# Sliding-window scores in blocks of one batch and two heads, with scale, maximum and sums inside ScalarE's exponentials, in a transformer layer on one core

### Which function is being tuned?

```python
q = rms(rope((x @ w_qc @ w_qup).reshape(b, t, 16, 128)), q_norm_w)
k = rope(rms(x @ w_k, k_norm_w)); v = x @ w_v
sws = where(mask, q @ k.T / sqrt(128), -inf)            # per sequence and head
p = softmax(concat([sws, sink_logit], -1))[..., :t]     # one extra logit per head
attn = p @ v + sparse_out                               # sparse_out: compressed block 0
o = einsum(attn in 4 groups of 4 heads, group_w) @ final_w
x = layernorm(x + o)
x = layernorm(x + x * scan(decay, ctx * ctx))
gate, pick = top 2 of 8 of softmax(x @ gate_w.T), rescaled to sum 1
y = sum over the 2 picked e of gate * (silu(x @ w1g[e].T) * (x @ w1u[e].T)) @ w2[e].T
y += sigmoid(x @ shared_gate) * shared_ffn(x)
out = layernorm(x + y)
```

### What does the change do?

- Scores: each product now takes the queries of two heads of one sequence against that sequence's 64 keys, so a unit has 128x512 scores, none of the wrong sequence, and the two units in flight have a bank each. For this ScalarE's copy of the turned queries sorts them by sequence.
- Softmax: VectorE takes the maximum of the raw scores; ScalarE does eight exponentials of 128x64 that read PSUM, with scale, bias and the sum of the row inside. VectorE's scaling and sum, and GpSimd's subtraction, go. VectorE moves the sums of squares to the new layout with four small operations.
- The copy of the turned probabilities goes from ScalarE to VectorE.
- Product with the values: eight of 64x64 outputs in place of four of 128x128. The sparse row is added in VectorE's copy of the result (two operations in place of four), and its product in `final` goes.
- Slot tiles: the down product is plain fp32, from unsplit operands; the split of `hT` and of the down weights goes.
- End: the picked rows come in four loads of two tiles in place of two loads of six and two; GpSimd's powers are for two tiles at a time.

The core of the diff:

```diff
             def exp(u):
-                act.wait_ge(s_sub, 2 * (u + 1))
+                act.wait_ge(s_max, 2 * (u + 1))
...
                 nc.scalar.activation(sk_sb[:, u % 2], sk_sb[:, u % 2], ACT.Exp).then_inc(s_exp, 1)
-                nc.scalar.activation(s_sb[:, u % 2], s_sb[:, u % 2], ACT.Exp).then_inc(s_exp, 1)
+                for k in range(HALF):
+                    i = nc.scalar.activation(s_sb[:, u % 2, k],
+                                             ps_s[:, (u % 2) * CHUNK + k * SEQ:(u % 2) * CHUNK + (k + 1) * SEQ], ACT.Exp,
+                                             bias=nm_sb[:, u % 2, k:k + 1], scale=q_r[:, u % 2, k:k + 1],
+                                             accum_out=l_sb[:, u % 2, k:k + 1])
+                i.then_inc(s_exp, 1)
...
             def scores(u):
-                if u >= 1:
-                    pe.wait_ge(s_s1, 2 * u)
...
+                t, c0 = u // 2, (u % 2) * CHUNK
+                if u >= 2:
+                    pe.wait_ge(s_exp, 2 * (u - 1))
...
-                for b in range(2):
-                    mm(ps_s[:, b * 512:(b + 1) * 512], idb_sb[:], mask_sb[:], start=True, stop=False,
-                       skip_group_check=True)
-                    pe.wait_ge(s_qT, 2 * u + b + 1)
-                    for h in range(4 * b, 4 * b + 4):
-                        i = mm(ps_s[:, h * P:(h + 1) * P], qT[:, u % 2, h * P:(h + 1) * P], kT[:, tok(u // 2)],
-                               start=False, stop=h == 4 * b + 3, skip_group_check=True)
+                mm(ps_s[:, c0:c0 + CHUNK], idb_sb[:], mask_sb[:], start=True, stop=False, skip_group_check=True)
+                for pr in range(4):
+                    pe.wait_ge(s_qT, 2 * u + pr // 2 + 1)
+                    for b in range(2):
+                        k0, keys = c0 + (4 * b + pr) * SEQ, t * P + b * SEQ
+                        i = mm(ps_s[:, k0:k0 + SEQ], qT[:, u % 2, b * 512 + pr * P:b * 512 + (pr + 1) * P], kT[:, keys:keys + SEQ],
+                               start=False, stop=pr == 3 and b == 1, skip_group_check=True)
...
             def down_e(i, at_w):
...
-                    mm(dst, th, e_hi[0:HALF_MOE, cols], start=a == 0, stop=False)
-                    mm(dst, tl, e_hi[0:HALF_MOE, cols], start=False, stop=False)
-                    j = mm(dst, th, e_lo[0:HALF_MOE, cols], start=False, stop=a == 1)
+                    j = mm(dst, hT[:, i % 2, a * P:(a + 1) * P], e_raw[0:HALF_MOE, cols], start=a == 0, stop=a == 1)
...
+            def blocks(u):
+                dve.wait_ge(s_q_ss, HALF * (u + 1))
+                for b in range(2):
+                    for hp in range(2):
+                        heads = q_ss[b * 64:b * 64 + 64, u % 2].rearrange("p (r h) -> p h r", h=2)[:, hp]
+                        i = nc.vector.tensor_scalar(q_r[hp * 64:hp * 64 + 64, u % 2, b * 4:b * 4 + 4], heads, D * RMS_EPS,
+                                                    None, ALU.add)
+                i.then_inc(s_q_p, 1)
+
+            def maxes(u):
                 dve.wait_ge(s_s_mm, u + 1)
+                blk = ps_s[:, (u % 2) * CHUNK:(u % 2 + 1) * CHUNK].rearrange("p (k j) -> p k j", j=SEQ)
+                nc.vector.tensor_reduce(m_sb[:, u % 2], blk, AX_X, ALU.max).then_inc(s_mx, 1)
+                dve.wait_ge(s_mx, 3 + 2 * u + 1)
                 dve.wait_ge(s_q_r, u + 1)
+                nc.vector.scalar_tensor_tensor(nm_sb[:, u % 2], m_sb[:, u % 2], -1.0, q_r[:, u % 2], ALU.mult, ALU.mult) \
+                    .then_inc(s_mx, 1)
+                dve.wait_ge(s_mx, 3 + 2 * u + 2)
+                tt(nm_sb[:, u % 2], nm_sb[:, u % 2], nsink_b[:, u % 2], ALU.min).then_inc(s_max, 1)
+                dve.wait_ge(s_max, 2 * u + 1)
+                tt(sk_sb[:, u % 2], nm_sb[:, u % 2], sink_b[:, u % 2], ALU.add).then_inc(s_max, 1)
...
+            def evac_pT(u):
+                dve.wait_ge(s_pT_t, u + 1)
...
+                nc.vector.tensor_copy(pT[:, u % 2], ps_p[:]).then_inc(s_pT, 1)
...
-            for t in range(TILES):
-                pool.wait_ge(s_ln3, t + 1)
...
+            for i in range(TILES // 2):
+                ts = slice(2 * i, 2 * i + 2)
+                pool.wait_ge(s_ln3, 2 * i + 2)
...
+            for j in range(BEFORE + 4, NIT):
+                picked_both(j - BEFORE - 4)
+                h(j)
+            for t in range(4):
+                stats(t)
+            picked_both(2)
+            picked_both(3)
+            for t in range(4, 6):
+                stats(t)
```

More of the change, by code:

```diff
@@ L259, in build @@
         xg = over("xg", [P, XB, XW], "gw_hi", 4 * SW + 4 * HID)
[L260 to L261 removed]
+        hT = over("hT", [HALF_MOE, 2, 2 * P], "z_sb")
         eg = over("eg", [P, 2, I_MOE], "s_sb")
@@ L264, in build @@
         ye = over("ye", [P, YB, HID], "r1", 1024)
-        acc = over("acc", [P, TILES, HID], "late_sb")
+        acc = over("acc", [P, TILES, HID], "acc_lo")
         yy = over("yy", [P, TILES, 2, HID], "wqup_lo")
@@ L286, in build @@
         ld_x = [sem(f"ld_x{i}") for i in range(XB)]
-        ld_y = [sem(f"ld_y{i}") for i in range(2)]
-        s_table, s_sgf = sem("s_table"), sem("s_sgf")
+        ld_y = [sem(f"ld_y{i}") for i in range(TILES // 2)]
+        s_table, s_q_p = sem("s_table"), sem("s_q_p")
         s_qc_mm, s_v_mm, s_k_mm, s_c_mm = sem("s_qc_mm"), sem("s_v_mm"), sem("s_k_mm"), sem("s_c_mm")
@@ L383, in load_expert @@
                     r0, c0 = e * I_MOE + a * HALF_MOE, e * EW + 2 * UP + a * HID
-                    load(e_raw[:, c0:c0 + HID], rows[r0:r0 + P], ld_e[e])
+                    load(e_raw[0:HALF_MOE, c0:c0 + HID], rows[r0:r0 + HALF_MOE], ld_e[e])
             def store(t):
@@ L455, in _ @@
                 sp.wait_ge(s_sc[b], 16 * len(range(b, SLOT_TILES, YB)))
-            for i, (t0, t1) in enumerate(((0, 6), (6, TILES))):
-                load(yy[:, t0:t1], picked[2 * t0 * P:2 * t1 * P].rearrange("(t p r) d -> p t r d", p=P, r=2), ld_y[i])
+            for i in range(TILES // 2):
+                load(yy[:, 2 * i:2 * i + 2],
+                     picked[4 * i * P:4 * (i + 1) * P].rearrange("(t p r) d -> p t r d", p=P, r=2), ld_y[i])
             for t in range(TILES):
@@ L884, in pv @@
                         pe.wait_ge(s_x1p, t)
[L885 to L889, removed]
+                for b in range(2):
+                    for g in range(2):
+                        for hp in range(2):
+                            p0 = (2 * b + g) * P + hp * SEQ
+                            i = mm(ps_o[g * 64:g * 64 + 64, hf * P + b * SEQ:hf * P + (b + 1) * SEQ],
+                                   vg[:, t % 2, b, hp, 2 * hf + g], pT[:, u % 2, p0:p0 + SEQ],
+                                   start=hp == 0, stop=hp == 1)
                 i.then_inc(s_pv, 1)
@@ L902, in final @@
             def final(t):
-                pe.wait_ge(s_oT, 4 * (t + 1))
+                pe.wait_ge(s_oT, 2 * (t + 1))
+                if t == 0:
+                    pe.wait_ge(ld["fw"], 16)
                 for k in range(KH):
[L905 to L909, removed]
+                    i = mm(ps_o[:, 0:HID], oT[:, t % 2, k], fw_sb[:, k], start=k == 0, stop=k == KH - 1)
+                i.then_inc(s_fin, 1)
             def x2_turn(t, ps):
@@ L970, in _ @@
                     pe.wait_ge(s_pT, n - 1)
-                    pe.wait_ge(ld["small"], 32)
+                    pe.wait_ge(ld["small"], 16)
                     for t in range(TPC):
@@ L1416, in k_weight, with sinks @@
                 tt(k_n[i][:], k_n[i][:], bc(qnw_sb[:].unsqueeze(1), [P, KT, D]), ALU.mult).then_inc(s_k_dve, 1)
-            def scale(u):
+            def sinks():
+                of_h = sink_sb[:].rearrange("p (f r h) -> p h f r", f=2, h=2)
+                for hp in range(2):
+                    rows = slice(hp * 64, hp * 64 + 64)
+                    nc.vector.tensor_copy(sink_b[rows].rearrange("p f (b r) -> p f b r", b=2),
+                                          bc(of_h[rows, hp].unsqueeze(2), [64, 2, 2, 4])).then_inc(s_mx, 1)
+                dve.wait_ge(s_mx, 2)
+                nc.vector.tensor_scalar(nsink_b[:], sink_b[:], -1.0, None, ALU.mult).then_inc(s_mx, 1)
```

168 lines of the change are left out of this document (62 added, 106 removed).

### What does the profiler show before the change?

One profiled execution on the slowest core, in us unless ns is written; L12 is line 12 of the kernel. 1 busy time (PEld: TensorE's weight loads), 2 busy tenths in 40 slices (PEclk: granted clock), 3 DMA queues, 4 the chain that ended last, 5 costly groups with the idle time before them and its releaser, 6 DMA issues.

```text
span 307.4 us, 5718 instructions
## 1 busy us (share of the span) xinstructions
PE 265.3 (86%) x1623; PEld 219.6 (71%) x1623; DVE 216.4 (70%) x491; ACT 171.6 (56%) x560; POOL 185.4 (60%) x227
## 2 busy tenths in 40 slices
PE   7999879897898997998898896998989999999440
PEld 2757639686696886777696665887769999999420
DVE  0388977989999999896998857679554445432580
ACT  1698863786666966759292640572145556552033
POOL 8485667796868787987686647748004343442064
PEclk9999999999997999999999999899999999999855
DMA  6960303056378665644009349612243443113512
GB/s 216 393 189 3 68 1 70 0 147 168 113 196 269 179 181 147 183 142 86 1 20 252 99 123 278 215 62 86 74 129 98 132 128 117 60 68 116 193 51 85
DMA packets 60157, 39.51 MB, mean 129 GB/s; under 512 B 35952, under 2 KB 55792, under 8 KB 60128
## 3 DMA queue, kind: packets, MB, share of 16 engines
q1 hardware_dynamic: 39648, 24.02, 27.5%
q10 hardware_dynamic: 18608, 9.89, 11.2%
q0 software_dynamic: 1872, 5.25, 4.8%
HBM read 18.77 MB, written 16.18 MB: 114 GB/s over the span
## 4 chain that ended last, share of the span: by engine, by line
DVE 31%; PE 30%; POOL 17%; issue 12%; DMA 5%; ACT 3%; ACTq 0%; SPq 0%; POOLq 0%; DVEq 0%
DVE s_sb L1427 5%; POOL slots L1266 4%; PE ps_q L1064 3%; DVE m_sb L1432 3%; DVE l_sb L1442 3%; POOL s_sb L1213 2%; PE ps_q L1065 2%; PE ps_q L1066 2%; DMA yy<-picked 2%; POOL q_r L1167 2%; DVE x2p L1477 2%; DVE l_sb L1444 2%; PE ps_t L1049 2%; PE ps_t L1074 2%; DVE x2T_lo L1494 2%
## 5 line engine op out<-in xcount | busy, mean ns | idle before, releaser
L1273 POOL DMA_INDIRECT picked<-ye,xg x23 | 22.1, 962 | 41.7 <-ACT ye L675 41.4
L507 ACT ACTIVATE junk<-ps_q 128x128 f32<-128x128 f32 x128 | 33.5, 305 | 6.6 <-issue 6.6
L861 PEld LDWEIGHTS ps_s<-kT,xT_sb 128*128 128x128 f32 x256 | 33.7, 192 | 1.1
L861 PE MATMUL ps_s<-kT,xT_sb 128*128 128x128 f32 x256 | 33.7, 275 | 0.0
L1038 PE MATMUL ps_s<-sw_dn,s_sb 128*128 128x256 f32 (+1 forms) x96 | 27.5, 424 | 6.1 <-DVE s_sb L1659 5.2
L507 ACT ACTIVATION_READ_ACCUMULATOR junk<-ps_q 128x1 f32 x128 | 29.6, 236 | 0.0
L496 ACT COPY qs<-ps_q 128x512 f32<-128x512 f32 x32 | 18.7, 599 | 16.5 <-PE ps_q L738 15.1
L1167 POOL TENSOR_TENSOR q_r<-q_r,nhalf 128x8 f32<-128x8 f32 x16 | 26.6, 1663 | 1.3
L1205 POOL TENSOR_TENSOR qs<-q_a,q_b 128x512 f32<-128x512 f32 x16 | 22.4, 1398 | 7.3 <-DVE q_b L1392 7.3
L1038 PEld LDWEIGHTS ps_s<-sw_dn,s_sb 128*128 128x128 f32 (+1 forms) x96 | 18.9, 211 | 10.1 <-DVE s_sb L1659 7.4
L1219 POOL TENSOR_TENSOR s_sb<-s_sb,l_sb 128x512 f32<-128x512 f32 x16 | 18.4, 1149 | 12.1 <-DVE l_sb L1446 12.1
(11 more groups left out here) (262 smaller groups left out, 822.6 us busy)
## 6 DMA issues: line engine op xcount, KB each, us to landing
slots<-pad ACTq DMA_DIRECT2D x8, 1024.0 KB, 4.7
vg<-vg_tok SPq DMA_DIRECT2D x32, 128.0 KB, 2.5
xg<-slots SPq DMA_DIRECT2D x23, 136.0 KB, 2.1
e_raw<-wffn_in SPq DMA_DIRECT2D x18, 128.0 KB, 3.5
sw_raw<-wffn_in SPq DMA_DIRECT2D x6, 256.0 KB, 3.3
yy<-picked SPq DMA_DIRECT2D x1, 1536.0 KB, 6.8
xT_sb<-xT_in SPq DMA_DIRECT2D x2, 512.0 KB, 5.5
w_raws<-w_qup_in SPq DMA_DIRECT2D x2, 512.0 KB, 8.2
```

The source lines that it names most:

```text
L507: nc.scalar.activation(junk[:, c % 2], ps_q[:, h * D:(h + 1) * D], ACT.Square, accum_out=q_ss[:, u % 2, h:h + 1]).then_inc(s_q_ss, 1)
L861: i = mm(ps_s[:, h * P:(h + 1) * P], qT[:, u % 2, h * P:(h + 1) * P], kT[:, tok(u // 2)], start=False, stop=h == 4 * b + 3, skip_group_che ...
L1273: nc.gpsimd.indirect_dma_start(out=picked, out_offset=bass.IndirectOffsetOnAxis(ap=xg[:, i % XB, HID:HID + 1].bitcast(U32), axis=0), in_=y ...
```

### How long did it take before?

| | us |
|---|---|
| median of 3 runs | 307.91 (307.51 to 308.49) |
| profiled execution, its own time | 309.23 |
| span of the profile | 307.4 |

### What was predicted before the run?

VectorE was taken to bound the attention loop, TensorE the slot tiles, the picked-row load with GpSimd's norm the end. 9 + 6 - 4 = 11 us, plus 1 us from smaller splits, gave 296 us, 8 in 10 between 288 and 305.

### Faster or slower?

Slower: a run takes 5.0% more time than it did.

The changed kernel took 324.8 us (median of 4 runs, 323.27 to 329.39) against 308.2 us before: a ratio of 1.0496, 95% interval 1.0434 to 1.0557. It is slower by about 5%. The execution profiled took 323.27 us, its span 321.3 us.

What follows compares the result with a forecast made beforehand.

Steps and rivals of the forecast that it cites:

- I give the unit 0.55 us: Attention loop: each unit gets 0.55 us shorter, 9 us over 16, as VectorE loses about 0.8 us of work per unit.
- ScalarE's idle 2.6 us: Attention loop: ScalarE stands idle about 2.6 us of a unit's 8.7 us, set against up to 0.7 us more work.
- ScalarE no longer waits for GpSimd's subtraction: Attention loop: ScalarE's wait for that subtraction goes, a reason given for the 0.55 us per unit; no size of its own.
- Slot tiles, 4 us lost: Slot tiles: plain fp32 products take 0.86 us against 0.70 us for six passes; TensorE has no gap, 23 tiles lose 4 us.
- Smaller splits, 1 us: Expert weights: smaller splits into high and low parts gain 1 us.
- End, 6 us: End: four loads and paired powers start VectorE's adds and statistics 3 us earlier, GpSimd no longer trails by 4: 6 us less.
- The counter-case: Attention loop: ScalarE's ring already sets the unit, 0.7 us more paid 16 times; 318 us. Only "slower" got a chance, 0.07.

### Why was the prediction wrong?

The forecast was 296 us, from 9 us gained in the attention loop, 6 us at the end and 1 us in splits, less 4 us in the slot tiles. It came out at 324.8 us because the loop, from the second query product to its last exponential, took 22.0 us longer (170.5 against 148.5 us), not 9 us less.

**The failed step: "I give the unit 0.55 us."** It was taken from the work that left VectorE, the fullest engine. That work did leave: VectorE's busy time fell from 216 to 186 us. But three other things set the loop's pace in its place. TensorE's lower clock and a late start made the loop slower; ScalarE's short exponentials kept it from becoming faster.

*The granted clock.* The step had no term for TensorE in the loop: that it would neither wait nor slow down was taken for granted. In the changed kernel TensorE waited, 18.6 us between 60 and 175 us for VectorE's copy of the turned probabilities alone, and its granted clock from 25 to 100 us was 0.75 to 0.86, a mix of its two levels, where it had been 0.93 to 1.00. At the lower level the scores of a unit take 3.5 us in place of 1.9 us. From the third query product to the last the loop lost 14.9 us, and 12.0 of them lie in the six units where the clock was 0.75 to 0.80 and had been 1.00; in the four units that ran at 1.00 a unit took 9.0 us, against 8.8 us before. Filler matmuls that nobody reads, in the places where TensorE waits, held the clock at 1.00 from 50 us on and made the kernel 8 us faster (315.5 us); the loop ended 9.5 us earlier. The Trainium skill says of this clock (TensorE: Matmul & The Clock Gate, What's actually happening) that the throttled state is the default, and activity releases it; the trace agrees, with 0.75 in the stretch that holds 4.5 us of idle TensorE, and 0.93 in the same stretch with filler.

*A late start.* The small operations that bring the query norms into the new layout stand ahead of GpSimd's first power, and the low part of the group weights behind it; that part began 6.7 us later (27.8 against 21.0 us), and TensorE idled 4.5 us. With the low part first the kernel took 318.8 us, 4.4 us less in the traced executions. The step counted these operations by their 0.17 us and not by who waits for them.

*ScalarE's ring.* The step priced eight short exponentials at the 0.25 us of a square of a query, up to 0.7 us per unit, and set that against ScalarE's idle 2.6 us. They start 0.385 us apart, 3.1 us per unit where the wide one took 0.63 us. Fixed scale and bias in place of per-row operands brought this to 0.195 us; 0.29 us was left without the sum alone, or with one operand less. The Trainium skill has the rule for operands (ScalarE: Activation LUTs, What ACT_TABLE_LOAD costs: each per-row pointer operand adds about 93 ns); the trace agrees, with 0.095 us. And the idle time was not room: ScalarE's copies, exponentials and squares, and the next query product that waits for them, follow each other in a ring. With TensorE's clock held up by filler the unit took 9.13 to 9.45 us with ScalarE 21 to 22.6 of 25 us busy; cutting the exponentials to their shortest form there ended the loop 8.7 us earlier (175.6 against 184.3 us). Without filler, shorter exponentials in three quarters of the units gained nothing (322.45 us in one run), so the ring showed as the limit only where the clock was held.

Filler and short exponentials together end the loop 18.2 us earlier, in traces of one execution each, and leave 3.9 us against the kernel before (175.6 against 171.7 us); that kernel's third query product was still 4.5 us late (34.0 against 29.5 us). That the late start is what is left there is inferred: no run mends all three. The 1.1 us by which filler brought that product forward are the clock's as well, since both kernels waited until 31.4 us for the low part, and the products behind it then started 0.42 to 0.57 us apart in one and 0.23 to 0.31 us in the other. With the low part first and filler in the loop alone the kernel took 316.8 us, no less than with filler alone: its loop was ahead by 2.7 us at the 15th query product and lost this in one unit of 16.2 us in place of 11.4 us, at the lower clock.

Undoing the moves gives the same picture. With the wide exponential back alone the kernel took 333.1 us, with the copy back on ScalarE alone 325.5 us, with both 313.1 us: by the waits in the traces, the exponentials keep ScalarE's ring long, the copy makes TensorE wait on VectorE's queue, and whichever is left holds the loop. With the start mended too it took 309.9 us, as before the change, but its loop still ended 7.5 us later than before (179.2 against 171.7 us), and the new end made up for most of that. With these three undone VectorE was full again, at 23.5 us of 25; why the new layout is still slower there was not tried.

**"ScalarE no longer waits for GpSimd's subtraction": right, but no gain came of it.** The wait ahead of the exponentials, 19.2 us between 25 and 172 us, went; ScalarE's wait for the query products rose from 15.1 to 21.0 us between 25 us and the loop's end.

**Slot tiles, 4 us lost: mis-sized.** The price of a plain down product was right (0.86 us), but the stretch grew by 0.6 us only (55.5 to 56.1 us). The six passes of before were counted at their spacing of 0.117 us; in one tile of the trace before, they stretch from 248.95 us to the next product at 249.74 us, 0.79 us and not 0.70, which makes 1.6 us over 23 tiles. Three-part products put back in the changed kernel shortened the stretch by 0.9 us and gave 326.0 us, no gain; plain ones in the kernel before with the new end lengthened it by 1.7 us.

**Smaller splits, 1 us: about right.** The stretch from the loop to the slot tiles fell by 3.4 us. The larger splits, put back with the three-part products, lengthened it by 2.0 us; the smaller ones shortened it by 1.2 us in the kernel before with the new end. Each is the difference of two traces.

**End, 6 us: right in sum.** From the last scaled slot tile to the end it fell from 30.4 to 25.0 us, and the new end alone in the kernel before gave 304.0 us, 1.35% faster (0.7 to 2.0%). The adds did start 3.5 us earlier after the last scaled tile (7.2 against 10.7 us), but VectorE's last statistics came only 1.1 us earlier (19.9 against 21.0 us); the other 4.3 us are the shorter trail of GpSimd's norms and the stores behind them (5.1 against 9.4 us).

**The counter-case was close.** It named ScalarE's ring, with 318 us; it priced the ring at 0.7 us more per unit, where 3.1 us less the wide exponential's 0.63 and the copy's 0.60 make 1.9, and knew neither clock nor start. That its sum came near 324.8 us is in part luck: in the four units that ran at the full clock, the unit was only 0.2 us longer than before.

### What carries over to other kernels?

Work taken from the fullest engine is worth only as much as the next ring of waits allows: follow the changed engine's queue once round, with what it waits for, before its idle share is counted as room. Price a narrow operation by its own form, since operands and sums per row can cost more than its columns, and ask of every small operation put into an in-order queue what stands behind it. Where TensorE is nearly full, a change that makes it wait can cost twice, by the wait and by the clock after it.

### What did the runs show of the hardware that was not expected?

- Adding matmuls that nobody reads made a kernel faster by 8 us (323.3 to 315.4 us in the traced executions), with the granted clock from 50 to 175 us at 1.00 in place of 0.80 to 1.00.
- Taking the row sum from a short exponential saved as much as taking a per-row operand: 0.385 to 0.29 us in both cases.
- The same four small operations of 64x4 on VectorE took 0.168 us each on average in the changed kernel and 0.369 us in the one with the wide exponential back. The median stayed at 0.165 to 0.167 us: single ones lasted up to 1.06 us, in a trace where GpSimd's 1.04 us subtraction ran beside them. That the subtraction slowed them was not tried.
- Score products of half the columns were not shorter: at the full clock a unit's 16 passes with 64 columns took 1.89 us, where two groups of 8 passes with 128 columns had taken 1.05 us each.
